# Fills, rows and expert weights issued in step with the batches of the first attention

### Which function is being tuned?

```python
x = x + _L0_xattn_ref(_layernorm(x), ctx_512, Wq, Wkv, Wo)           # 16 heads of 8
x = x + _L0_ffn_ref(_layernorm(x), Wr, br, W1, b1, W2, b2)           # 8 experts, the best one
x = x + _L1_xattn_ref(_layernorm(x), ctx_512, ...)                   # two attentions with MLPs
x = x + _L1_ffn_ref(_layernorm(x), router_w, w1, w2)                 # 64 experts, the best 4
```

### Which lines change?

The change touches what SP issues during the first attention, and the counts in the waits that depend on it. Before the fill of batch u, for u from 2 on, SP waits until `s_zT` has reached u, that is, until batch u - 1 has its zT. `start_rows1` becomes eight transfers of 8 experts each, in the even batches 18 to 32, and the pads become a function of their own, issued in batch 34. The first experts' weights are loaded one expert at a time in the even batches 36 to 50, and the biases in batch 52. The transfers counted by `s_ffnw` become 18 and those counted by `s_init1` become 9, so the four waits for them name 288 and 144.

```diff
--- before.py
+++ after.py
@@ -449,17 +449,21 @@
 
             xs1_v = xs1_d.rearrange("(p e) c -> p e c", e=E1)
 
-            def start_rows1():
-
-                sp.dma_start(xs1_v[:, :, 0:P], zeros[:, :].unsqueeze(1).to_broadcast([P, E1, P]))\
+            def start_rows1(k):
+
+                e = slice(8 * k, 8 * k + 8)
+                sp.dma_start(xs1_v[:, e, 0:P], zeros[:, :].unsqueeze(1).to_broadcast([P, 8, P]))\
                     .then_inc(s_init1, 16)
+
+            def start_pads1():
+
                 sp.dma_start(xs1_v[:, :, P:P + 2],
                              padlist1[:, :].bitcast(F32).rearrange("p (e c) -> p e c", c=2)).then_inc(s_init1, 16)
 
             def load_experts0(k):
 
-                if k < 4:
-                    e = slice(2 * k, 2 * k + 2)
+                if k < 8:
+                    e = slice(k, k + 1)
                     sp.dma_start(w1T0[:, e, :], t["w1T0"][:, e, :]).then_inc(s_ffnw, 16)
                     sp.dma_start(w2T0[:, e, :, :], t["w2T0"][:, e, :, :]).then_inc(s_ffnw, 16)
                 else:
@@ -476,16 +480,21 @@
                 if u and u.batch == 0:
                     load_rest()
                     start_lists()
+                if u and u.batch >= 2:
+                    sp.wait_ge(s_zT, u.n(1, 0))
+                    sp.nop(nofuse=True)
                 if u:
                     sp.dma_start(c_rows[u.batch], zeros4).then_inc(s_c0, 16)
                 if u and u.batch in (10, 14):
                     load_matrices((u.batch - 10) // 4)
                 if u and u.batch in (12, 16):
                     load_vectors((u.batch - 12) // 4)
-                if u and u.batch == 18:
-                    start_rows1()
-                if u and u.batch in (20, 22, 24, 26, 28):
-                    load_experts0((u.batch - 20) // 2)
+                if u and 18 <= u.batch < 34 and u.batch % 2 == 0:
+                    start_rows1((u.batch - 18) // 2)
+                if u and u.batch == 34:
+                    start_pads1()
+                if u and 36 <= u.batch <= 52 and u.batch % 2 == 0:
+                    load_experts0((u.batch - 36) // 2)
 
             pipeline_a(sp, half_a)
 
@@ -723,7 +732,7 @@
 
 
             pe.wait_ge(s_map, 1)
-            pe.wait_ge(s_ffnw, 160)
+            pe.wait_ge(s_ffnw, 288)
 
             def tokens_in(u, q):
 
@@ -1051,7 +1060,7 @@
                     weights0(i * RING + k + 2)
 
             act.wait_ge(s_map, 1)
-            act.wait_ge(s_ffnw, 160)
+            act.wait_ge(s_ffnw, 288)
             weights0(0)
             weights0(1)
             ring_rounds(act, TILES0, tile0, lambda last: None)
@@ -1234,7 +1243,7 @@
 
 
             pool.wait_ge(s_c0, 16 * (CROWS // (4 * P)))
-            pool.wait_ge(s_init1, 32)
+            pool.wait_ge(s_init1, 16 * 9)
 
 
             def mask_pair(u, k):
@@ -1509,7 +1518,7 @@
                 v_.tensor_tensor(li3b[a][:, :], li3b[a][:, :], li1b[a][:, :], ALU.subtract)
 
 
-            dve.wait_ge(s_ffnw, 160)
+            dve.wait_ge(s_ffnw, 288)
 
             def expert(i, k):
                 return dve.value_load(etile_i[0:1, bass.ds(i * RING + k, 1)], min_val=0,
```

### What did one profiled run look like?

How to read it: one execution, slowest core, us unless ns; L and a number is a source line. 1 busy time by engine, 2 the same in 40 slices (tenths; PEclk the granted TensorE clock), 3 DMA queues, 4 the chain that set the end, 5 groups by cost and what they waited for, 6 DMA issues and landing times. The chain is left out here.

```text
span 2558.1 us, 87791 instructions
## 1 busy us (share of the span) xinstructions
PE 2261.2 (88%) x31528; PEld 1777.5 (69%) x31528; DVE 1955.0 (76%) x6038; ACT 1635.4 (64%) x3410; POOL 1539.6 (60%) x2510
## 2 busy tenths in 40 slices
PE   6889999967887999999999999999999999985656
PEld 5667777746875777777777777777777777763543
DVE  4668888855564788888888888888888888864558
ACT  4446666634554778778878787787878778763210
POOL 1445555542543567777777767677777767654456
PEclk9889999978997999999999999999999999985775
DMA  9990000002210011100000000000000000000247
GB/s 213 128 250 11 11 12 12 11 13 64 55 45 5 5 50 47 46 12 9 9 8 8 6 7 7 7 5 6 7 5 6 6 6 5 4 2 23 61 131 241
DMA packets 146602, 99.60 MB, mean 39 GB/s; under 512 B 47450, under 2 KB 129406, under 8 KB 145790
## 3 DMA queue, kind: packets, MB, share of 16 engines
q1 hardware_dynamic: 129534, 78.24, 13.4%
q0 software_dynamic: 16640, 15.76, 2.2%
HBM read 51.59 MB, written 56.80 MB: 42 GB/s over the span
## 5 line engine op out<-in xcount | busy, mean ns | idle before, releaser
L1258 POOL DMA_INDIRECT xs_d<-xpay,dest x256 | 267.8, 1046 | 138.1 <-issue 133.5
L1679 DVE TENSOR_REDUCE rdx<-core 128x16 f32<-128x1920 f32 (+1 forms) x128 | 282.8, 2210 | 52.7 <-PE core L797 52.6
L1160 POOL TENSOR_SCALAR st_h<-st_h 128x1 f32<-128x1 f32 x192 | 44.2, 230 | 368.2 <-DVE st_h L1357 368.0
L1098 ACT ACTIVATE kbd<-core 128x1024 f32<-128x1024 f32 (+1 forms) x256 | 246.0, 1012 | 8.2 <-PE core L835 8.2
L830 PE MATMUL core<-qT,pTm 32*128 32x128 f32 (+1 forms) x4096 | 194.7, 306 | 0.4 <-ACT nm3T L1084 0.4
L797 PEld LDWEIGHTS core<-pTm,qT 32*128 32x128 f32 x4096 | 125.8, 186 | 97.9 <-ACT qT L1102 93.3
L868 PE MATMUL bank<-li,shared 128*128 128x128 f32 x1024 | 147.5, 288 | 31.6 <-ACT shared L1120 31.5
L830 PEld LDWEIGHTS core<-qT,pTm 32*128 32x128 f32 (+1 forms) x4096 | 161.9, 186 | 19.3 <-issue 10.9
L1412 DVE TENSOR_REDUCE rdx<-core 128x8 f32<-128x960 f32 x128 | 142.2, 1153 | 32.0 <-PE core L632 31.5
L1120 ACT ACT_TABLE_LOAD x128 | 164.2, 1283 | 2.3
L783 PE MATMUL bank<-yT,wk 128*128 128x128 f32 (+1 forms) x1024 | 147.8, 287 | 19.5 <-DVE denT L1618 17.5
(11 more groups left out here) (243 smaller groups left out, 7004.8 us busy)
## 6 DMA issues: line engine op xcount, KB each, us to landing
c_d<-zeros SPq DMA_DIRECT2D x64, 256.0 KB
big<-c_d SPq DMA_DIRECT2D x64, 256.0 KB, 3.4
big<-in_w SPq DMA_DIRECT2D x3, 2048.0 KB, 8.4
qT<-xs_d SPq DMA_DIRECT2D x72, 64.0 KB, 1.8
vS<-xs_d SPq DMA_DIRECT2D x64, 65.0 KB, 1.9
xs_d<-zeros SPq DMA_DIRECT2D x1, 4096.0 KB
yb<-y_d SPq DMA_DIRECT2D x64, 64.0 KB, 1.8
xs_d<-xpay,dest POOLq DMA_INDIRECT x256, 2.2
```

Of the source, the lines that this page charges most:

```text
L1098: af(pTb[0:u.T, 2 * k:2 * k + 2, :], core[0:u.T, 2 * k:2 * k + 2, :], ACT.Exp, scale=SCALE).then_inc(s_pexp, 1)
L1258: g_.indirect_dma_start(out=xs1_d, out_offset=bass.IndirectOffsetOnAxis(ap=dest[:, v.bs, k:k + 1], axis=0), in_=xpay[:, v.bs, k, :], in_of ...
L1679: v_.tensor_reduce(nm_part[0], core[:, :, 0:4 * T].rearrange("p g (c t) -> p g c t", c=4), AX.X, ALU.max, negate=True)
```

### How fast was the old version?

| | |
|---|---|
| median of 3 runs | 2556.6 us (2545.61 to 2557.62) |
| span of the profiled execution | 2558.1 us |
| busy share of the span: PE, DVE, ACT, POOL | 88%, 76%, 64%, 60% |
| first attention in the trace | from 0 to about 570 us |
| bytes moved by DMA | 99.60 MB |

### What was expected?

The attention was taken as bound by TensorE, with instructions late behind transfers. 29.5 us lost less a residual of 7.4 (1.2 + 6.2) gave a 22.1 us gain and 2534.5 us; range from 5 us below 2527 up to 2557.

### What happened to the run time?

Faster: a run takes 0.53% less time than it did.

The changed kernel takes 2540.1 us (median of 6 runs, 2538.5 to 2546.9) against 2553.4 us of the kernel before beside it (2545.6 to 2559.1). The ratio is 0.9947 with a 95% interval from 0.9926 to 0.9968: 13 us faster, inside the predicted range, 5.6 us above the predicted time. The change gave some 13 us where the sum said 22.

A forecast was written before the change was run, and what follows sets the result against it.

The forecast's parts named there:

- The waits cost nothing: SP's queue: waiting fills delay later transfers, but their readers come after the attention, with over 40 us of cover; cost nothing.
- The row parts: Batches 18 to 32: eight parts of about 3.6 us DMA time cause one small TensorE gap, 1.2 us, bounds 0 and 14.
- The pads: Batch 34: the unsplit pads cause one gap with a fall of the clock, 6.2 us, bounds 0 and 12.4.
- The weights: Batches 36 to 50: 2 us of transfer per two batches, shorter than a row part, so 0 lost.
- the prediction's own signs: Batches 7 to 17 at 7.58 us each; no unreleased PE gap, clock 1.00 from 75 to 168 us; experts near 555.
- The early part: Stretch from 40 to 72 us: fills and matrices leave it, and it had lost nothing, so 0.
- what this change can recover: Batches 7 to 17: 105.3 us where ten batches at 7.58 us take 75.8, so 29.5 us recoverable.
- its list of who waits: Behind SP's waits: readers of matrices, weights, rows and fills, all after the attention, ACT's first at 577 us.
- Instruction supply is not the cause: Rival for the attention: the gaps are PE's own and moving transfers moves nothing; 2556.6 us, chance 0.05.
- The collisions are kept: Rival for the attention: packet kind, not queue length, delays instructions, so five gaps return singly; about 2556 us, chance 0.18.
- Spread collisions cost more: Rival for the spread transfers: single gaps each pay 6.2 us, eight cost 20 us more; 2577 us, chance 0.08.
- the first rival: The collisions are kept: during the attention packet kind counts, since fills alone at share 1.11 do no harm; chance 0.18.

The follow-up runs named there:

- the later executions: The changed kernel run twice more without any edit, on another chip: ratios 0.9903 and 0.9943 to the kernel before.
- the third execution: The changed kernel run once more without any edit, beside the kernel with matrices moved early: ratio 0.9943 to the kernel before.
- the shifted program: The changed kernel with 62 more transposes of the identity matrix at the start of TensorE's program: one run, 45.0 us lost in batches 7 to 63.
- only paced: The kernel before with only the wait for the batches added before the fills, row fill and pads whole in batch 18: ratio 0.9981 to the kernel before.
- split and not paced: The changed kernel without the wait in front of the fills, its small parts issued as fast as the queue takes them: ratio 0.9976 to the kernel before.

### Why was the prediction right, and where its sum was off?

**Right.** Direction, range and mechanism. The range alone proves little, since it reached up to 2557 us and so held the unchanged 2556.6 too. The mechanism was that instructions come late behind a long queue of transfers: in the kernel before, the nine packets of q8 that start between 75 and 165 us start 3.8 to 10.0 us after the edge before was passed; beside the row parts and the weights of the changed kernel, in three traces, they do so after 4.8 us at most. 22.4 us are gained in batches 7 to 17, and the end of the attention passes what is left of them on to the span. The waits cost nothing: all that SP moves was in place when its readers came, and later stages kept their length. The row parts were priced at 1.2 us; batches 18 to 34 take 129.8 us after and 305.15 - 176.29 = 128.9 before: 0.9 (1.5 and 2.1 more than before in the later executions). The pads were priced at 6.2 us, at batches 35 and 36; 22.9 - 16.3 = 6.6. The weights were priced at 0, and behind batch 36 up to 63 the changed kernel is 1.0 us quicker. Of the prediction's own signs some came only in part: batches 7 to 17 take 8.29 us each and not 7.58, PE still has a gap of 1.17 us without a releaser there, the clock from 126 to 150 us is 0.86 and not 1.00, and ACT starts on the experts at 563.98 us and not near 555.

**The step that failed: "The early part. Fills and matrices leave the stretch from 40 to 72 us, which lost nothing: 0."** It looked only at the stretch that they leave. The matrices and vectors go to batches 10 to 16, and there they cost: 7.1 us are left between batches 7 and 17, 5.8 of them at 15 and 16, where the matrices in another place leave 1.4 to 2.5. That the same transfers had lost nothing at 46 to 73 us showed only that no edge of TensorE's instructions was in trouble there: the four packets of q8 that start between 40 and 73 us do so at most 2.3 us after the edge before, the one of the third execution 12.0 us. The sum with this term measured, by the first traces: 22.4 - 0.9 - 6.6 + 1.0, less 0.7 us up to batch 7 and 2.1 in the last batches' drain, is 13.1 us, the 13.0 of the spans within rounding.

**The size of what could be had** was too large as well. 29.5 us were called "what this change can recover", as if batches 7 to 17 would take 7.58 us each without SP. With SP silent, in one trace, 3.6 us are lost there, and 19.5 from batch 7 to 63.

**The pads: right price by luck, half the reason.** The first trace met the price; in the two later executions the same two batches lose 10.1 us each, 9.0 more than before. Long runs of 8-byte packets hold back instructions, and also the landing of POOL's own scatters, which the prediction didn't name; its list of who waits ended with SP's queue and the readers of what SP moves.

**The rivals.** "Instruction supply is not the cause" fell for the gaps on the grid, with the shifted program and with the packets that end them. "The collisions are kept" was wrong at the change's own scale (row parts lost 0.9 us where the whole fill, only paced, lost 22 with its pads), and not refuted below it: eighths of the pads and sixteenths of the rows brought no gain that shows. "Spread collisions cost more" came to two places instead of eight. The reason the first rival gave for itself, that fills at full share do no harm, is wrong: all at once they hold a packet of q8 back by 7.4 us and lose 6.5 us in two batches.

**Open.** The gain of the change is 0.5% in the first comparison, 1.0 and 0.6% in two on another chip; the intervals of the three overlap. Why a given packet of q8 comes late in one execution and not in the next was not settled, nor why the batches 59 to 62 lose time without any transfer of SP: there, too, the packet for 7394 starts 4.3 us late with SP silent.

### What carries over to other kernels?

When a transfer is moved, price it where it arrives, not only where it leaves, and include the engines that wait for transfers of their own. Compare a stretch that loses time with the same stretch without the suspect before calling the whole loss recoverable: here about half of the attention's loss was there without SP's transfers. Pacing and splitting needed each other here, and below the size chosen further splitting showed no gain. Where an engine stands idle with no releaser, count its instructions up to the gap and look for the packet of its instruction queue that ends just before it goes on.

### What did the runs show of the hardware that was not expected?

Of 53 idle gaps of TensorE without a releaser, of 0.8 us or more, 44 stand on a grid of 256 instructions, about 124 weight loads, in its own program, and keep to it when the work is shifted; 42 of these end 1.2 to 3.0 us after a packet of the instruction queue q8. The longest lasted 7.35 us, behind 1581 weight loads in the kernel that is split and not paced. A packet of q8 that starts 0.75 us after the edge before in quiet stretches started up to 12.0 us after it beside matrices. A transfer of 64 KB in pieces of 8 bytes kept its packets going for 10.0 us in the changed kernel's first trace and 15.2 in the kernel before; in seven of eight traces that issue it in batch 34, POOL waited 5.7 to 10.4 us for the landing of a scatter of its own.
